# Value products of a chunk in one group, and queries projected two chunks ahead

## The chip, the cores and the metric

One core of a Trainium2 chip. The metric is the device time of the whole kernel in microseconds; smaller is better. Engines: PE is TensorE (PEld its weight loads), DVE is VectorE, ACT is ScalarE, POOL is GpSimd, SP is SyncE; a q behind a name means that engine's queue of instructions.

## The reference

A gated cross attention block followed by a gated mixture of experts, all in float32.

```python
x = x + tanh(g_xattn) * attention(layernorm(x), ctx, mask)   # x: 2048 x 256, ctx: 1601 x 256, 16 heads of 64
# q = ln(x) @ Wq, k = ctx @ Wk, v = ctx @ Wv; softmax(q k^T / 8, masked) @ v, then @ Wo
x = x + tanh(g_ffn) * moe(layernorm(x))                      # 8 experts, 2 chosen, hidden width 512
```

In the attention a key whose mask is false gets the lowest float. The mask of this input keeps keys among the last 401 alone: the kernel checks that, and then takes a path that computes those 401 keys only.

## The kernel before

The attention works on **chunks**: a chunk is 512 queries (four tiles of 128) and one pair of heads. There are 32 (CHUNKS), in four rounds of eight, and with eight pairs of heads a round covers one group of queries. A **duo** is one tile of 128 queries and the two heads of the pair. Each engine runs its own written-out list of **steps** n = 0, 1, 2, ...; step n belongs to duo n, and steps 4m to 4m+3 to chunk m. There are 128 duos, and some steps behind them for what lags. Inside an engine everything runs in the order in which it is written; engines meet only at semaphores.

What a duo goes through, with its lines:

- TensorE, scores (L1321): qT (64 rows per head) against kT, 401 keys, into two of the banks ps_s and ps_t. Up to step 23 one duo per step; from step 24 on (BURST) two duos together in every even step. Scores of duo d wait until VectorE has masked duo d-3 (d-2 before the bursts).
- VectorE, in step n: reciprocals of the sums of duo n-1 (`inverses`, L1056), in steps 4m+3 the residual of half an out projection (L1086), masking with minimum of duo n (L1067, two instructions), transposes of duo n-2 into blocksT (L1079), and some routing.
- ScalarE, in step n: copies that are due (below), routing, then the two exponentials of duo n (L692, each with a reading of its sum).
- GpSimd, in step n: scales the probabilities of duo n-1 (L567).
- SyncE, and ScalarE's queue: 16 transfers per chunk (12 and 4, L339) that regroup blocksT into probsT. They wait for the chunk's last transpose and for the value product of two chunks before.

Once per chunk:

- TensorE, queries (L1264): four records into the bank ps_a, in step 4m+1 for chunk m+1. ScalarE copies them into qT (two buffers) in step 4m+2, ahead of the exponentials (L656).
- TensorE, value product (L1348): chunk m-3 into the bank ps_o, on half of the array's columns for each head; records s = 0, 1 (`part` 0) in step 4m-1, s = 2, 3 (`part` 1) in step 4m. It waits for the landed probsT and for the copy of the former product. ScalarE copies it into oT in step 4m+1, ahead of that step's exponentials (L707).
- TensorE, out projection (L1358): half of two chunks, in step 4m+2, into ps_a. Before it TensorE waits for q_ready, since the queries lie in the same bank.
- The routing of one group of 512 tokens takes 30 stages, one per step, from step 47 on, again from step 79 and 111. Its transposes (L1287, stages 8 and 9), logits (L1295, stage 12) and counts (L1303, L1305, stage 17) go through TensorE into ps_a as well, and ScalarE copies them out (L676, L680, L686).

After the attention the experts run tile by tile (L1522, L1543, L1550); the change does not touch them.

Of the kernel before, what the change touches and what calls it, by code (L numbers as in the profile page):

```python
# [13 lines left out]
P = 128  # L14
# [7 lines left out]
HP = H // 2  # L22
GT = 4
GQ = GT * P
NR = NT // GT
CHUNKS = NR * HP
# [6 lines left out]
NS = 4  # L33
# [34 lines left out]
K_STEPS = {0: 2, 6: 3, 7: 4, 8: 5, 10: 6, 12: 7}  # L68
BURST = 24
XN_STEP = 20  # L70
LAST_WO = DUOS + 10
STEPS_FAST = DUOS + 12

# [6 lines left out]
def build(nc, x, ctxT, mask, g_xattn, g_ffn, Wq, Wk, Wv, Wo, WgT, W1T, W2T, W3T, out):  # L80
    with ExitStack() as ctx:
# [64 lines left out]
        with ExitStack() as attn:  # L146
            xnT = sb("xnT", [P, KT, S], F32, attn)
            wq_sb = sb("wq_sb", [P, KT, H * HD], F32, attn)

            with ExitStack() as fast:  # L150
                biases = sb("biases", [P, NT, LASTK], BF16, fast)
                kT = sb("kT", [P, HP, LASTK], F32, fast)
                qT = sb("qT", [P, 2, GQ], F32, fast)
# [47 lines left out]
        ps_o = psum("ps_o")  # L201
        ps_a = psum("ps_a")
# [12 lines left out]
        xnT_ps, xnT_ready = sem("xnT_ps"), sem("xnT_ready")  # L215
# [79 lines left out]
        def settled(eng):  # L295


            eng.wait_ge(w_in[0], 16)
            eng.wait_ge(w_in[1], 16)
            eng.wait_ge(wk1_in, 16)  # L300
            eng.wait_ge(wo_in, 16)
            eng.wait_ge(wv_in, 16)
            eng.wait_ge(g_in, 32)
            eng.wait_ge(pads_set, 2)
            eng.wait_ge(k_ready, 3)
            eng.wait_ge(xnT_ready, 2)
            eng.wait_ge(biases_ready, MASK_DMAS)
            eng.wait_ge(words_seen, MASK_DMAS)
            eng.wait_ge(mask_seen, MASK_DMAS)
            eng.wait_ge(q_ready, 2)  # L310
            eng.wait_ge(v_ps, PRE - 2)
            eng.wait_ge(v_ready, PRE - 3)
            eng.wait_ge(masked_ready, 2 * PRE)
            eng.wait_ge(probs_ready, 2 * PRE)
            eng.wait_ge(inv_ready, PRE - 1)
            eng.wait_ge(scaled, PRE - 1)
            eng.wait_ge(blocks_ready, PRE - 2)

        def wo_bank(g, half):
            return ps_s[2 + half] if g == CHUNKS // 2 - 1 else ps_a  # L320
# [324 lines left out]
        def _(act):  # L645
# [7 lines left out]

            def queries(c):
                act.wait_ge(q_ps, c + 1)
                act.copy(qT[:, c % 2, :], ps_a[:, :]).then_inc(q_ready, 1)  # L656

            def move_xnT(c):
                act.wait_ge(xnT_ps, c + 1)
# [50 lines left out]
            def step_of(n):  # L710
                if n == PRE:
                    gates_tanh()
                if 3 <= n < 3 + 2 * NS:
                    values(n - 3)
                if n - 1 in K_STEPS:
                    keys(K_STEPS[n - 1])
                if XN_STEP < n <= XN_STEP + 3:
                    move_xnT(2 * (n - XN_STEP))
                    move_xnT(2 * (n - XN_STEP) + 1)
                if n % 4 == 2 and n // 4 + 1 < CHUNKS:  # L720
                    queries(n // 4 + 1)
                if n % 4 == 1 and 0 <= n // 4 - 3 < CHUNKS:
                    outputs(n // 4 - 3)
                r, s = group_of(n)
                if r is not None:
                    routing(r, s)
                if n < DUOS:
                    exps(n)
                if n + 1 < MASK_DMAS:
                    mask_words(n + 1)  # L730
                if n % 4 in (2, 3) and 0 <= (n - 6) // 4 < CHUNKS:

                    c = (n - 6) // 4
                    if n == 6:
                        act.wait_ge(pads_set, 2)
                    act.wait_ge(blocks_ready, GT * (c + 1))
                    if c >= 2:
                        act.wait_ge(pv_ready, c - 1)
                    for g in (0, 1) if n % 4 == 2 else (2, 3):

                        for b in (2, 3) if c == CHUNKS - 1 else (3,):
                            regroup(act, c, g, b)
# [506 lines left out]
        def _(pe):  # L1249
# [11 lines left out]
            def queries(c):  # L1261
                i, p = c // HP, c % HP
                for k in range(KT):
                    mm = pe.matmul(ps_a[:, :], wq_sb[:, k, p * P:(p + 1) * P], xnT[:, k, i * GQ:(i + 1) * GQ],  # L1264
                                   start=(k == 0), stop=(k == KT - 1))
                mm.then_inc(q_ps, 1)

# [98 lines left out]
            def step_of(n):  # L1366
                if n == PRE - 1:
                    pe.wait_ge(flag_step, 5)
                    pe.matmul(ps_t[1][0:1, 0:1], ones[:, 0:1], rowflag[:, 0:1], start=True, stop=True).then_inc(flag_sum, 1)
                r, s = group_of(n)  # L1370
                if n < BURST:
                    scores(n)
                elif n % 2 == 0 and n < DUOS:
                    scores(n)
                    scores(n + 1)
                if 2 <= n < 2 + 2 * NS:
                    values(n - 2)
                if n in K_STEPS:
                    if K_STEPS[n] == 4:
                        pe.wait_ge(wk1_in, 16)  # L1380
                    keys(K_STEPS[n])
                if XN_STEP <= n < XN_STEP + 3:
                    if n == XN_STEP:
                        pe.wait_ge(k_ready, HP)
                    transpose_xn(2 * (n - XN_STEP) + 2)
                    transpose_xn(2 * (n - XN_STEP) + 3)
                if n % 4 == 1:

                    if halves_before(n):
                        pe.wait_ge(x2_ready, halves_before(n))  # L1390
                    if s == 10:
                        pe.wait_ge(rowsT_ready, 2 * r + 2)
                    if s == 14:
                        pe.wait_ge(logits_ready, r + 1)
                    if s == 18:
                        pe.wait_ge(counts_ready, r + 1)
                    if n // 4 + 1 == 4:
                        pe.wait_ge(w_in[1], 16)
                    if n // 4 + 1 == HP:
                        pe.wait_ge(xnT_ready, 2 * NR)  # L1400
                    if n // 4 + 1 < CHUNKS:
                        queries(n // 4 + 1)
                if n % 4 == 2 and 0 <= (n - 18) // 4 < CHUNKS:
                    pe.wait_ge(q_ready, min(n // 4 + 2, CHUNKS))
                    if n == 18:
                        pe.wait_ge(wo_in, 16)
                    if n == LAST_WO:
                        pe.wait_ge(masked_ready, 2 * DUOS)
                    out_projection((n - 18) // 8, (n - 18) // 4 % 2)
                    if n == LAST_WO:  # L1410
                        out_projection((n - 18) // 8, 1)
                if n % 4 == 3 and 0 <= (n - 11) // 4 < CHUNKS:
                    probs_v((n - 11) // 4, 0)
                if n % 4 == 0 and 0 <= (n - 12) // 4 < CHUNKS:
                    probs_v((n - 12) // 4, 1)
                if s in (8, 9, 12, 17):
                    pe.wait_ge(x2_ready, halves_before(n))
                    routing(r, s)
# [206 lines left out]
```

## Time and profile before

| | us |
|---|---|
| median of three timed runs | 641.75 (640.74 to 644.36) |
| the profiled execution, its own time | 643.77 |
| its span, from the first instruction to the last | 642.0 |
| TensorE busy in the span | 599.8 |
| VectorE busy | 403.9 |
| GpSimd busy | 308.5 |
| ScalarE busy | 272.2 |

The attention ends at about 410 us; the rest is the experts. A busy TensorE is not one at its peak, since its records overlap and their ends are modelled; the distance from the start of one group of records to the start of the next is the better price of a group.

### The profile page before, as it was taken

To read this page: it belongs to the slowest core of one execution; us is meant where nothing else is said; L and a number is where in the kernel's file an instruction comes from. 1 tells how busy PE (TensorE), PEld (TensorE's weight loads), DVE (VectorE), ACT (ScalarE), POOL (GpSimd) and SP (SyncE) were. 2 spreads that over 40 slices of the span, in tenths; PEclk is the share of its full clock that TensorE was granted. 3 is DMA by queue.
4 is the path that set the end of the run, shared out by engine and by line. 5 is a ranking of instruction groups with operands and counts; after the bars stand their busy time and mean duration, and the time that the engine had idled before them with its cause. 6 is when DMAs were issued, how large, how long until landed. Compare 5 with 4: busy or idle time off the path is not lost.

```text
span 642.0 us, 10818 instructions
## 1 busy us (share of the span) xinstructions
PE 599.8 (93%) x2850; PEld 336.5 (52%) x2851; DVE 403.9 (63%) x1233; ACT 272.2 (42%) x705; POOL 308.5 (48%) x270
## 2 busy tenths in 40 slices
PE   4899999999999999999999998469999999999993
PEld 2444455555555555554555563236666666656662
DVE  3579978898988888979888977124353322222221
ACT  2755666565565655556565652112321122222110
POOL 3643545555464697564796646202275322222221
PEclk9999999999999999999999998979999999999997
DMA  8944676777776788676786849689857544333322
GB/s 313 310 108 107 119 161 149 159 161 161 150 147 168 157 197 189 137 176 148 169 211 147 179 110 190 197 251 306 257 94 172 76 66 59 49 50 46 43 29 26
DMA packets 115889, 95.43 MB, mean 149 GB/s; under 512 B 38768, under 2 KB 109424, under 8 KB 115824
## 3 DMA queue, kind: packets, MB, share of 16 engines
q1 hardware_dynamic: 93264, 71.65, 46.5%
q10 hardware_dynamic: 15840, 14.07, 9.8%
q0 software_dynamic: 6720, 8.95, 8.3%
q8 instruction: 28, 0.46, 0.3%
q14 instruction: 37, 0.30, 0.2%
HBM read 27.72 MB, written 12.36 MB: 62 GB/s over the span
## 4 chain that ended last, share of the span: by engine, by line
PE 76%; DVE 8%; issue 4%; ACT 4%; DMA 3%; SPq 2%; ACTq 0%; POOLq 0%; POOL 0%; DVEq 0%
PE ps_s L1522 19%; PE ps_o L1348 13%; PE ps_o L1550 9%; PE ps_s L1321 9%; PE ps_a L1264 7%; PE ps_a L1358 7%; PE ps_t L1321 3%; DVE blocksT L1079 3%; DVE probs L1067 2%; PE ps_t L1543 2%; PE ps_o L1334 2%; ACT probs L692 2%; DMA w_sb<-W3T_dram 1%; PE ps_a L1295 1%; PE ps_t L1257 1%
## 5 line engine op out<-in xcount | busy, mean ns | idle before, releaser
L567 POOL TENSOR_TENSOR probs<-probs,inv_sum 128x802 f32<-128x802 f32 x128 | 195.0, 1524 | 146.2 <-DVE inv_sum L1056 145.1
L692 ACT ACTIVATE probs<-probs,neg_max 128x401 f32<-128x401 f32 x256 | 159.3, 624 | 122.4 <-DVE neg_max L1067 120.1
L1522 PE MATMUL ps_s<-w_sb,xgT 128*128 x288 | 139.0, 607 | 5.4 <-DVE xgT L1203 5.4
L1079 DVE STREAM_TRANSPOSE blocksT<-probs 128x832 f32<-128x832 f32 x128 | 133.1, 1040 | 0.7 <-POOL probs L567 0.7
L618 POOL DMA_INDIRECT out_dram<-yg,ids x36 | 56.1, 1558 | 157.9 <-DVE yg L1214 127.2
L1348 PE MATMUL ps_o<-probsT,v_sb 128*64 128x512 f32 x512 | 124.0, 607 | 3.4 <-DMA probsT<-blocksT 3.3
L1067 DVE CUSTOM_DVE_ANT_0 probs<-ps_s,biases 128x401 f32<-128x401 f32 x188 | 100.2, 571 | 34.9 <-PE ps_s L1321 33.8
L816 ACT COPY gatedT<-ps_t 128x512 f32<-128x512 f32 x36 | 21.1, 585 | 156.1 <-PE ps_t L1543 138.0
L1321 PEld LDWEIGHTS ps_s<-kT,qT 64*128 64x128 f32 x752 | 62.1, 186 | 40.7 <-issue 32.5
L1321 PE MATMUL ps_s<-kT,qT 64*128 64x201 f32 (+1 forms) x752 | 82.4, 345 | 0.7 <-ACT qT L656 0.7
L1198 DVE TENSOR_TENSOR gated<-ps_s,silu 128x512 f32<-128x512 f32 x36 | 24.8, 690 | 92.2 <-PE ps_s L1522 85.6
L1522 PEld LDWEIGHTS ps_s<-w_sb,xgT 128*128 128x128 f32 x288 | 53.0, 195 | 44.6 <-issue 43.0
L1550 PE MATMUL ps_o<-w_sb,gatedT 128*128 x288 | 68.1, 379 | 0.8 <-ACT gatedT L816 0.8
L1550 PEld LDWEIGHTS ps_o<-w_sb,gatedT 128*128 128x128 f32 x288 | 54.8, 190 | 23.8 <-issue 18.2
L1264 PE MATMUL ps_a<-xnT,wq_sb 128*128 128x512 f32 x128 | 63.1, 615 | 3.9 <-ACT rowsT L676 2.3
L1348 PEld LDWEIGHTS ps_o<-probsT,v_sb 128*64 128x64 f32 x512 | 31.5, 137 | 60.0 <-issue 55.5
L1358 PE MATMUL ps_a<-wo_sb,oT 128*128 128x256 f32 x240 | 60.6, 396 | 1.7 <-ACT qT L656 1.2
L1358 PEld LDWEIGHTS ps_a<-wo_sb,oT 128*128 128x128 f32 x240 | 43.6, 191 | 14.3 <-issue 6.0
L692 ACT ACTIVATION_READ_ACCUMULATOR probs<-probs,neg_max 128x1 f32 x256 | 48.0, 187 | 0.0
L1264 PEld LDWEIGHTS ps_a<-xnT,wq_sb 128*128 128x128 f32 x128 | 21.8, 189 | 38.4 <-issue 38.4
L1067 DVE CUSTOM_DVE_ANT_0 probs<-ps_t,biases 128x401 f32<-128x401 f32 x68 | 36.3, 571 | 8.2 <-PE ps_t L1321 8.0
L1214 DVE TENSOR_SCALAR yg<-ps_o,xw 128x256 f32<-128x256 f32 x36 | 17.4, 484 | 32.5 <-PE ps_o L1550 30.6
(147 smaller groups left out, 476.0 us busy)
## 6 DMA issues: line engine op xcount, KB each, us to landing
probsT<-blocksT SPq DMA_DIRECT2D x285, 96.0 KB
probsT<-blocksT SPq DMA_DIRECT2D x95, 128.0 KB
probsT<-blocksT ACTq DMA_DIRECT2D x99, 96.0 KB
xg_blocks<-x_regrouped SPq DMA_DIRECT2D x156, 32.0 KB
probsT<-blocksT ACTq DMA_DIRECT2D x33, 128.0 KB
w_sb<-W1T_dram SPq DMA_DIRECT2D x8, 512.0 KB, 4.4
w_sb<-W2T_dram SPq DMA_DIRECT2D x8, 512.0 KB, 5.5
w_sb<-W3T_dram SPq DMA_DIRECT2D x8, 512.0 KB, 7.2
```

The costliest lines, as they stand in the source:

```text
L567: pool.tensor_tensor(duo, duo, inv_sum[:, u:u + 2].unsqueeze(2).to_broadcast([P, 2, LASTK]), ALU.mult)\
L618: pool.indirect_dma_start(out=out, out_offset=bass.IndirectOffsetOnAxis(ap=ids[:, slot:slot + 1], axis=0), in_=yg[:, buf, :], in_offset=No ...
L692: act.activation(probs[:, b, 0:LASTK], probs[:, b, 0:LASTK], ACT.Exp, bias=neg_max[:, b:b + 1], scale=-1.0, accum_out=sum_exp[:, b:b + 1]) ...
L1067: dve.tensor_tensor_reduce(probs[:, b, 0:LASTK], scores_bank(u)[:, 0:LASTK], biases[:, tile, :], HD ** -0.5, 3e38, ALU.add, ALU.min, neg_m ...
L1079: dve.transpose(blocksT[:, c % 2, :, :, t * 32:(t + 1) * 32].rearrange("p c u n -> p u c n"), probs[:, u:u + 2, :].rearrange("p u (c n) -> ...
L1198: dve.tensor_tensor(gated[:, :], ps_s[1][:, :], silu[:, :], ALU.mult).then_inc(gated_ready, 1)
L1264: mm = pe.matmul(ps_a[:, :], wq_sb[:, k, p * P:(p + 1) * P], xnT[:, k, i * GQ:(i + 1) * GQ], start=(k == 0), stop=(k == KT - 1))
L1321: mm = pe.matmul(scores_bank(2 * d + odd)[:, k0:k1], qT[h0:h0 + HD, c % 2, t * P:(t + 1) * P], kT[h0:h0 + HD, c % HP, k0:k1], start=True, ...
L1348: mm = pe.matmul(ps_o[odd * HD:(odd + 1) * HD, :], v_sb[:, s, 2 * (c % HP) + odd, :], probsT[:, c % 2, s, :, odd, :], start=(s == 0), stop ...
L1358: mm = pe.matmul(wo_bank(g, half)[:, n * D:(n + 1) * D], oT[:, c % 4, t * P:(t + 1) * P], wo_sb[:, c % HP, :], start=(c == 2 * g), stop=(c ...
L1522: mm = pe.matmul(bank[:, :], xgT[:, buf, k, :], w_sb[:, bass.ds(expert, 1), (n * KT + k) * FH:(n * KT + k + 1) * FH].squeeze(1), start=(k ...
L1550: mm = pe.matmul(ps_o[:, 0:D], gatedT[:, k, :], w_sb[:, bass.ds(expert, 1), 2 * KT * FH + k * D:2 * KT * FH + (k + 1) * D].squeeze(1), sta ...
```

## The change

A new constant QUERIES_O = 4. Queries of chunks 0 to 3 are projected as before, in ps_a and in step 4m+1 for chunk m+1. Queries of chunk c >= 4 go to ps_o, the bank of the value products, in step 4m+3 for chunk c = m+2, behind a wait for the copy of the last value product. ScalarE copies them in step 4m+3, behind the exponentials. Both parts of a value product run in step 4m, behind the scores, and wait for the copy of the queries. The waits for the residual and for ScalarE's routing copies move from step 4m+1 to step 4m+2, behind the scores and ahead of the out projection, which no longer waits for q_ready.

```diff
--- before.py
+++ after.py
@@ -68,6 +68,7 @@
 K_STEPS = {0: 2, 6: 3, 7: 4, 8: 5, 10: 6, 12: 7}
 BURST = 24
 XN_STEP = 20
+QUERIES_O = 4
 LAST_WO = DUOS + 10
 STEPS_FAST = DUOS + 12
 
@@ -315,6 +316,9 @@
             eng.wait_ge(inv_ready, PRE - 1)
             eng.wait_ge(scaled, PRE - 1)
             eng.wait_ge(blocks_ready, PRE - 2)
+
+        def q_bank(c):
+            return ps_a if c < QUERIES_O else ps_o
 
         def wo_bank(g, half):
             return ps_s[2 + half] if g == CHUNKS // 2 - 1 else ps_a
@@ -653,7 +657,7 @@
 
             def queries(c):
                 act.wait_ge(q_ps, c + 1)
-                act.copy(qT[:, c % 2, :], ps_a[:, :]).then_inc(q_ready, 1)
+                act.copy(qT[:, c % 2, :], q_bank(c)[:, :]).then_inc(q_ready, 1)
 
             def move_xnT(c):
                 act.wait_ge(xnT_ps, c + 1)
@@ -717,7 +721,7 @@
                 if XN_STEP < n <= XN_STEP + 3:
                     move_xnT(2 * (n - XN_STEP))
                     move_xnT(2 * (n - XN_STEP) + 1)
-                if n % 4 == 2 and n // 4 + 1 < CHUNKS:
+                if n % 4 == 2 and n // 4 + 1 < QUERIES_O:
                     queries(n // 4 + 1)
                 if n % 4 == 1 and 0 <= n // 4 - 3 < CHUNKS:
                     outputs(n // 4 - 3)
@@ -726,6 +730,8 @@
                     routing(r, s)
                 if n < DUOS:
                     exps(n)
+                if n % 4 == 3 and QUERIES_O <= n // 4 + 2 < CHUNKS:
+                    queries(n // 4 + 2)
                 if n + 1 < MASK_DMAS:
                     mask_words(n + 1)
                 if n % 4 in (2, 3) and 0 <= (n - 6) // 4 < CHUNKS:
@@ -1261,7 +1267,7 @@
             def queries(c):
                 i, p = c // HP, c % HP
                 for k in range(KT):
-                    mm = pe.matmul(ps_a[:, :], wq_sb[:, k, p * P:(p + 1) * P], xnT[:, k, i * GQ:(i + 1) * GQ],
+                    mm = pe.matmul(q_bank(c)[:, :], wq_sb[:, k, p * P:(p + 1) * P], xnT[:, k, i * GQ:(i + 1) * GQ],
                                    start=(k == 0), stop=(k == KT - 1))
                 mm.then_inc(q_ps, 1)
 
@@ -1384,24 +1390,20 @@
                         pe.wait_ge(k_ready, HP)
                     transpose_xn(2 * (n - XN_STEP) + 2)
                     transpose_xn(2 * (n - XN_STEP) + 3)
-                if n % 4 == 1:
+                if n % 4 == 2:
 
                     if halves_before(n):
                         pe.wait_ge(x2_ready, halves_before(n))
-                    if s == 10:
+                    if s == 11:
                         pe.wait_ge(rowsT_ready, 2 * r + 2)
-                    if s == 14:
+                    if s == 15:
                         pe.wait_ge(logits_ready, r + 1)
-                    if s == 18:
+                    if s == 19:
                         pe.wait_ge(counts_ready, r + 1)
-                    if n // 4 + 1 == 4:
-                        pe.wait_ge(w_in[1], 16)
-                    if n // 4 + 1 == HP:
-                        pe.wait_ge(xnT_ready, 2 * NR)
-                    if n // 4 + 1 < CHUNKS:
+                if n % 4 == 1:
+                    if n // 4 + 1 < QUERIES_O:
                         queries(n // 4 + 1)
                 if n % 4 == 2 and 0 <= (n - 18) // 4 < CHUNKS:
-                    pe.wait_ge(q_ready, min(n // 4 + 2, CHUNKS))
                     if n == 18:
                         pe.wait_ge(wo_in, 16)
                     if n == LAST_WO:
@@ -1409,9 +1411,21 @@
                     out_projection((n - 18) // 8, (n - 18) // 4 % 2)
                     if n == LAST_WO:
                         out_projection((n - 18) // 8, 1)
-                if n % 4 == 3 and 0 <= (n - 11) // 4 < CHUNKS:
-                    probs_v((n - 11) // 4, 0)
+                if n % 4 == 3 and QUERIES_O <= n // 4 + 2 < CHUNKS:
+
+                    c = n // 4 + 2
+                    if c == QUERIES_O:
+                        pe.wait_ge(w_in[1], 16)
+                        pe.wait_ge(v_ready, 2 * NS)
+                    if c == HP:
+                        pe.wait_ge(xnT_ready, 2 * NR)
+                    if c > QUERIES_O:
+                        pe.wait_ge(oT_ready, c - QUERIES_O)
+                    queries(c)
                 if n % 4 == 0 and 0 <= (n - 12) // 4 < CHUNKS:
+
+                    pe.wait_ge(q_ready, min(n // 4 + 2, CHUNKS))
+                    probs_v((n - 12) // 4, 0)
                     probs_v((n - 12) // 4, 1)
                 if s in (8, 9, 12, 17):
                     pe.wait_ge(x2_ready, halves_before(n))
```

## Rows read from the trace of the kernel before

**Rows 1.** The page's head.

```profile
span 642.0 us, 10818 instructions
```

**Rows 2.** Windows: stretch, busy us (instructions) of each engine, clock, DMA share, GB/s.

```profile
102.20:155.60 53.40, 53.40 (x301) 28.61 (x300) 46.15 (x125) 31.98 (x90) 30.45 (x20) 1.00 0.74 161
155.60:214.40 58.80, 57.37 (x331) 31.89 (x330) 51.56 (x165) 33.51 (x96) 32.27 (x24) 1.00 0.70 155
```

**Rows 3.** Timeline, TensorE, one chunk: start us, length us, line, shapes, records.

```profile
214.38 1.63 PE L1321 MATMUL ps_s<-kT,qT 64*128 64x201 f32 x16
215.94 1.99 PE L1358 MATMUL ps_a<-wo_sb,oT 128*128 128x256 f32 x8
217.87 1.94 PE L1348 MATMUL ps_o<-probsT,v_sb 128*64 128x512 f32 x8
219.73 0.95 PE L1321 MATMUL ps_t<-kT,qT 64*128 64x201 f32 x8
...
221.29 1.94 PE L1348 MATMUL ps_o<-probsT,v_sb 128*64 128x512 f32 x8
223.16 1.98 PE L1264 MATMUL ps_a<-xnT,wq_sb 128*128 128x512 f32 x4
225.08 0.95 PE L1321 MATMUL ps_s<-kT,qT 64*128 64x201 f32 x8
```

**Rows 4.** Timeline, TensorE, values and queries one after the other.

```profile
34.53 1.98 PE L1334 MATMUL ps_o<-wv_sb,ctx_last 128*128 128x512 f32 x4
36.35 1.88 PE L1264 MATMUL ps_a<-xnT,wq_sb 128*128 128x512 f32 x4
```

**Rows 5.** Timeline, TensorE, 16 value records in one group.

```profile
385.53 3.65 PE L1348 MATMUL ps_o<-probsT,v_sb 128*64 128x512 f32 x16
```

**Rows 6.** Timeline, ScalarE, the same chunk as rows 3.

```profile
219.25 0.63 ACT L692 ACTIVATE probs<-probs,neg_max 128x401 f32<-128x401 f32 x1 [1.94 <-DVE neg_max L1067]
...
223.28 0.58 ACT L707 COPY oT<-ps_o 128x512 f32<-128x512 f32 x1 [0.59 <-PE ps_o L1348]
223.76 0.63 ACT L692 ACTIVATE probs<-probs,neg_max 128x401 f32<-128x401 f32 x1
```

**Rows 7.** Timeline, VectorE, the same chunk.

```profile
217.97 0.75 DVE L1086 SCALAR_TENSOR_TENSOR xs<-ps_a,tanh_g,xs 128x512 f32<-128x512 f32 x1 [0.46 <-PE ps_a L1358]
218.64 0.57 DVE L1067 CUSTOM_DVE_ANT_0 probs<-ps_s,biases 128x401 f32<-128x401 f32 x1
...
220.62 0.17 DVE L1056 RECIPROCAL inv_sum<-sum_exp 128x2 f32<-128x2 f32 x1
220.74 0.58 DVE L1067 CUSTOM_DVE_ANT_0 probs<-ps_t,biases 128x401 f32<-128x401 f32 x1
...
225.12 0.17 DVE L1056 RECIPROCAL inv_sum<-sum_exp 128x2 f32<-128x2 f32 x1 [0.24 <-ACT probs L692]
```

**Rows 8.** Timeline, ScalarE, a query copy behind its exponentials.

```profile
76.52 0.63 ACT L692 ACTIVATE probs<-probs,neg_max 128x401 f32<-128x401 f32 x1 [0.30 <-DVE neg_max L1067]
...
77.76 0.56 ACT L656 COPY qT<-ps_a 128x512 f32<-128x512 f32 x1
```

**Rows 9.** Timeline, TensorE, the out projection that waits for this copy.

```profile
78.38 1.99 PE L1358 MATMUL ps_a<-wo_sb,oT 128*128 128x256 f32 x8 [0.89 <-ACT qT L656]
```

**Rows 10.** Timeline, ScalarE, the copy of rowsT.

```profile
187.52 0.58 ACT L676 COPY rowsT<-ps_a 128x512 f32<-128x512 f32 x1
```

**Rows 11.** Timeline, TensorE, queries after the rowsT copy, scores of 122, logits.

```profile
188.25 1.96 PE L1264 MATMUL ps_a<-xnT,wq_sb 128*128 128x512 f32 x4 [0.77 <-ACT rowsT L676]
...
371.39 0.95 PE L1321 MATMUL ps_t<-kT,qT 64*128 64x201 f32 x8
...
376.75 1.95 PE L1295 MATMUL ps_a<-wg_sb,rowsT 128*128 128x8 f32 x16
378.63 0.95 PE L1321 MATMUL ps_s<-kT,qT 64*128 64x201 f32 x8
```

**Rows 12.** Windows, three stretches of VectorE's routing in steps 4m+2: their sum.

```profile
sum 1.93, PE 1.93 PEld 0.71 DVE 1.76 ACT 0.06 POOL 0.00; mean PE 0.64 PEld 0.24 DVE 0.59 ACT 0.02 POOL 0.00
```

**Rows 13.** Timeline, VectorE, masking of step 127.

```profile
388.30 0.56 DVE L1067 CUSTOM_DVE_ANT_0 probs<-ps_s,biases 128x401 f32<-128x401 f32 x1
```

## The prediction

> **What bounds the kernel now.** I read the page's head first, then the windows, then the timeline of one engine at a time over one chunk. The profiled execution has a span of 642.0 us [rows 1] and a time of its own of 643.77 us; the three timed runs have a median of 641.75 us. So 1.8 us lie around the span, the same before and after, and what I add to the span I add to the median too. The changed steps lie in the first 400 us. From 102.2 to 155.6 us, five chunks without routing, TensorE is busy in all 53.40 us, VectorE in 46.15 us, and the clock is at its full level [rows 2]. The next five chunks, with the routing of one group, take 58.8 us, and TensorE is idle in 1.4 us of them [rows 2]. So a chunk costs what TensorE has queued: 10.7 us. VectorE has 9.2 us of work per chunk, so its slack is only 1.5 us, and it matters where in the chunk that slack lies.
>
> Rows 3 show one chunk on TensorE, each group's price being the distance to the next start: scores of two duos (steps 4m+2, 4m+3) 1.56 us, out projection 1.93, first half of a value product 1.86, scores (steps 4m+4, 4m+5) 1.56, second half 1.87, queries 1.92: together 10.70.
>
> **What the change saves on TensorE.** The order becomes scores, out projection, queries, scores, value product (16 records). Two of the six changes of matrix shape in a chunk fall away.
> - Value product: two groups of 8 cost 1.86 + 1.87 = 3.73. The one place where 16 such records already follow each other lasts 3.65 [rows 5] where 8 last 1.94, and a group's start-to-start is 0.07 under its length [rows 3], so 3.58. Saved: 0.15.
> - Out projection and queries, both on the whole array: in rows 4 four records of 512 columns cost 1.82 from start to start where the next group has the same shape, 0.10 under the 1.92 of rows 3, and the queries behind them last 1.88 instead of 1.98 [rows 3, 4]. So each neighbour gains 0.10: 1.83 and 1.82.
>
> Queue of a chunk, waits aside: 1.56 + 1.83 + 1.82 + 1.56 + 3.58 = 10.35, which is 0.35 less than now. The Trainium skill, "TensorEngine Tiling (Array Packing)", Key Properties, says that changing the tiling mode drains the array; taken alone, the rule makes this change a plain gain, which is the first rival below. The rows agree that a switch costs time, about 0.1 us on either side of it.
>
> **What it adds: a loop through ScalarE and VectorE.** Two facts of the program order meet.
> First, the output copy (L707) of chunk m-3 stands on ScalarE in step 4m+1 ahead of that step's exponentials. It waits for the whole value product. Now that product ends 1.87 us after the scores of step 4m+1; it will end 3.58 after them. VectorE's step 4m+2 begins with the reciprocals (L1056) of step 4m+1, ahead of the masking. Now there are 1.92 us of queries between the product's end and the scores of 4m+2, which hide all this: product end 223.16, copy 223.28, exponential 223.76, reciprocal 225.12 [rows 3, 6, 7], while the scores of the next duo only begin at 225.08. Afterwards nothing stands between.
> Second, TensorE's value product in step 4m+4 must wait for ScalarE's query copy, which stands behind the exponentials of step 4m+3, because the queries lie in the values' bank. Those exponentials stand behind VectorE's masking of 4m+3, and this behind the residual (L1086).
>
> I put the product's end, which is the start of scores 4m+2, at 0 and follow the loop:
> - output copy 0.12, exponentials of 4m+1 at 0.60 (+0.48), reciprocal 1.96 (+1.36) [rows 6, 7]; masking of 4m+2 at 2.08 (+0.12, as from 220.62 to 220.74) [rows 7].
> - Masking to the next reciprocal takes 1.98 (218.64 to 220.62): 4.06. The exponentials of 4m+2 need as long, so there is no room between. The residual follows at about 4.2. Its matmul would have allowed it at 1.56 + 2.03 = 3.59 (215.94 to 217.97), so the loop has overtaken it [rows 3, 7].
> - Residual to masking of 4m+3, 0.67 (217.97 to 218.64): 4.87. Exponentials 0.61 later (219.25): 5.48 [rows 6, 7]. From an exponential pair to the query copy right behind it 1.24 (76.52 to 77.76): 6.72 [rows 8]. From that copy's start to TensorE's start 0.62 (77.76 to 78.38) [rows 8, 9], or 0.73 as in the copy at 187.52 and the queries at 188.25 [rows 10, 11]: 7.34 to 7.45. Where the reciprocal and the residual follow each other without a gap, some 0.1 less. I take 7.33, with 7.28 and 7.45 as the ends.
>
> TensorE alone would start the product at 1.56 + 1.83 + 1.82 + 1.56 = 6.77. It waits 0.56, and the chunk becomes 7.33 + 3.58 = 10.91, against 10.69 or 10.70 now: **+0.22 us per chunk** (+0.16 to +0.34). The scores behind the wait feed VectorE, which is not hungry there: its own work runs from 4.87 to about 11 and then pauses until 12.9. What is queued behind the wait is the product itself and, behind it, the scores of 4m+6; both pass their delay round the loop. The waited-for loop acts at steps 4m+4 for m = 6 to 29, the pairs of scores: 24 chunks, **+5.3** (3.8 to 8.2).
>
> **Steps 11 to 25, single scores.** The projection for chunk 4 comes in addition into step 11, and from then on each is one chunk earlier; the last chunks have one less. I walked this part with the same prices. The extra projection is 1.82. In step 16 the product waits for the query copy behind the exponentials of step 15, where VectorE also normalises, which costs some 3 us; VectorE idles under the 3.6 us group; most is given back, since TensorE had waited 0.89 us in step 18 for the query copy [rows 9] and takes the later steps without the projection. I get the scores of step 26 at +2.1 us, from +1 to +3.5. The load of the second half of Wq and the last value copy, for which step 11 now waits, were waited for in steps 11 and 13 before and are long there.
>
> **Routing.** Now a round of routing adds 58.8 - 53.4 = 5.4 us to five chunks [rows 2], with waits for the copy of rowsT of 0.77 us [rows 11]. The change puts these waits behind a pair of scores, where they are covered. Afterwards a round adds what lies in the loop: VectorE's routing in steps 4m+2, 1.93 us in a round [rows 12]; the transposes and the copy of step 56, 0.6 + 0.1; the logits of step 59, 1.88 (376.75 to the next scores), less the 0.56 of waiting that they fill: 1.3; the counts 0.2. That is 4.1. The third round is only partly inside (I give it 0.2 less). In all **-2.4** (-4 to 0).
>
> **End of attention.** From the scores of step 122 to the masking of step 127 it takes 16.9 us now [rows 11, 13]. Without a projection the waits for it are gone; VectorE, with its own 2.0 us of routing, bounds this part. The same walk gives 15.9: **-1.0** (-2 to 0). What follows (transposes, regrouping transfers, last products, experts' loads) hangs on that masking and shifts along. The regrouping transfers start up to 1 us later in a chunk, because they wait for the product's end, but they are needed at its next start but one, and I cost them at nothing; if they were late, the product would wait for them, not for the queries.
>
> **Sum.** +5.3 + 2.1 - 2.4 - 1.0 = +4.0 us: 645.8 us against 641.75 (647.8 against the profiled 643.77), 0.6% slower.
>
> **Rivals.**
> 1. *The switches fall away and nothing waits.* For it: the savings are in the rows, TensorE is the bound, the copy of the queries has a chunk of lead over the scores. The tiling rule cited above points here. It needs the product to start at 6.77 in each chunk, so the loop would have to be 0.56 shorter, for instance if the exponentials of 4m+1 did not stand behind the output copy. Then 24 x -0.35 = -8.4, with the other terms (+2.1 - 2.4 - 1.0) 632 us. The point from which it decides is a wait of 0.35 per chunk, where the steady part is zero. Chance 0.10.
> 2. *The wait eats just the saving.* The loop is 0.2 shorter than I sum it, early steps and end cancel: 640 to 643 us. Chance 0.22.
> 3. *The loop is longer.* ScalarE's queue also issues regrouping transfers between the exponentials of 4m+2 and 4m+3, of 0.6 us mostly and sometimes far longer; each added 0.3 us in every chunk gives 24 x 0.3 = +7 and 653 us. It is against it that the exponentials wait for VectorE there anyway (219.25 comes 0.6 after the masking, at once) [rows 6, 7]. Chance 0.10.
> 4. *A landing is late.* The product needs the regrouped blocks two chunks after their last transpose; should it wait, I put it at 650 us. Chance 0.03.
>
> My forecast has 0.55; its own range is 643 to 650. About 0.5% (3.2 us) is what a measurement of this kernel can tell from no change. My forecast lies just above that bound, so part of it is "same". Faster by more than that: 0.13 (rival 1 and a little of 2). Within: 0.29. Slower: 0.58. The range leaves out most of rival 1 and the far end of 3: 639 to 651.
>
> **What would show it.** Right: in a steady chunk the 16 value records start about 0.56 us after the scores before them end, the wait named is ScalarE's qT copy; the chunk repeats at 10.9; the reciprocal comes 1.96 after the product's end, and VectorE pauses about 1.8 us before it; queries cost 1.8; L1264 waits no longer for rowsT. Wrong: products that start without a gap and a chunk of 10.35 (rival 1); product waits that name the transfers (rival 4); exponentials of 4m+3 that start well over 0.6 after their masking (rival 3); or an early part that does not lose 2 us.

## The result, and the profile after

| | before | changed | |
|---|---|---|---|
| median of the timed runs | 642.54 us (4 runs) | 650.14 us (4 runs) | ratio 1.0119, interval 1.0088 to 1.015 |
| the profiled execution, its own time | 643.77 | 650.01 | +6.24 |
| its span | 642.0 | 648.3 | |
| value product waits in a steady chunk | none | 0.50 us | |
| a steady chunk | 10.70 | 10.85 | +0.15 |

The kernel became 1.2% slower: +7.6 us by the medians, +6.24 between the two profiled executions. The terms below are taken from the latter. In the table the wait of the product is counted from the start of the scores before it plus their price of 1.56 us; the timeline's own idle time, 0.43 us, counts from the modelled end of the last record.

The head of the profile's page for the changed kernel (span, then the busy time of each engine):

```profile
span 648.3 us, 10810 instructions
...
PE 593.6 (92%) x2850; PEld 342.0 (53%) x2851; DVE 402.0 (62%) x1233; ACT 269.7 (42%) x705; POOL 308.9 (48%) x270
```

One steady chunk on TensorE, in the columns of [rows 3]; L1327, L1364, L1270 and L1354 are now the scores, the out projection, the queries and the value product:

```profile
138.55 0.95 PE L1327 MATMUL ps_t<-kT,qT 64*128 64x201 f32 x8
...
140.11 1.99 PE L1364 MATMUL ps_a<-wo_sb,oT 128*128 128x256 f32 x8
141.94 1.88 PE L1270 MATMUL ps_o<-xnT,wq_sb 128*128 128x512 f32 x4
143.75 0.95 PE L1327 MATMUL ps_s<-kT,qT 64*128 64x201 f32 x8
...
145.81 3.65 PE L1354 MATMUL ps_o<-probsT,v_sb 128*64 128x512 f32 x16 [0.43 <-ACT qT L660]
149.39 1.63 PE L1327 MATMUL ps_s<-kT,qT 64*128 64x201 f32 x16
```

Out projection 1.83 (140.11 to 141.94), queries 1.81, product 3.58 (145.81 to 149.39), as the savings in [rows 3 to 5] had it. But the pair of scores of 4m+4 and 4m+5, begun at 143.75, is over at 145.31 (1.56 us later), and the product begins at 145.81, released by the copy of qT. From 138.55 to 149.39 this chunk takes 10.84 us; most steady chunks take 10.85.

The same chunk on ScalarE (output copy, exponentials of 4m+1, exponentials of 4m+3, query copy) and on VectorE (reciprocals and masking at its start, residual, masking of 4m+3), which answer to [rows 6, 7]:

```profile
138.66 0.59 ACT L711 COPY oT<-ps_o 128x512 f32<-128x512 f32 x1 [2.12 <-PE ps_o L1354]
139.15 0.63 ACT L696 ACTIVATE probs<-probs,neg_max 128x401 f32<-128x401 f32 x1
...
143.95 0.63 ACT L696 ACTIVATE probs<-probs,neg_max 128x401 f32<-128x401 f32 x1 [1.37 <-DVE neg_max L1073]
...
145.19 0.56 ACT L660 COPY qT<-ps_o 128x512 f32<-128x512 f32 x1
```

```profile
140.51 0.17 DVE L1062 RECIPROCAL inv_sum<-sum_exp 128x2 f32<-128x2 f32 x1 [1.77 <-ACT probs L696]
140.63 0.58 DVE L1073 CUSTOM_DVE_ANT_0 probs<-ps_t,biases 128x401 f32<-128x401 f32 x1
...
142.70 0.73 DVE L1092 SCALAR_TENSOR_TENSOR xs<-ps_a,tanh_g,xs 128x512 f32<-128x512 f32 x1
143.34 0.57 DVE L1073 CUSTOM_DVE_ANT_0 probs<-ps_s,biases 128x401 f32<-128x401 f32 x1
```

The loop can be read off. The product before ended at 138.55; then come the output copy at 138.66, exponentials 139.15, reciprocal 140.51 (VectorE was idle for 1.77 us before it, for ScalarE's exponentials), masking 140.63, residual 142.70, masking 143.34, exponentials 143.95, query copy 145.19, product 145.81.

The early steps, TensorE (scores of step 16, value product, scores of steps 17 and 18), and the clock in three stretches around them:

```profile
70.94 0.95 PE L1327 MATMUL ps_s<-kT,qT 64*128 64x201 f32 x8
74.73 5.17 PE L1354 MATMUL ps_o<-probsT,v_sb 128*64 128x512 f32 x16 [2.84 <-ACT qT L660]
79.83 1.63 PE L1327 MATMUL ps_s<-kT,qT 64*128 64x201 f32 x16
```

```profile
66.00:70.00 4.00, 3.51 (x29) 2.46 (x28) 2.99 (x9) 1.92 (x5) 0.18 (x1) 1.00 0.00 0
70.00:74.70 4.70, 1.89 (x11) 0.82 (x9) 4.70 (x15) 3.14 (x9) 2.86 (x2) 0.97 0.93 203
74.70:79.80 5.10, 5.07 (x16) 1.43 (x16) 2.33 (x8) 1.33 (x4) 3.05 (x2) 0.69 0.86 149
```

The product waits 2.84 us for the query copy. In the 5.1 us behind it the granted clock is 0.69: 0.50 from 74.7 to 77.4 us and 1.00 from 78.3 on, so a mean over a part at 1.2 GHz and a part at 2.4. So 16 records take 5.10 us (74.73 to 79.83) instead of 3.58.

The end of the attention, TensorE (out projection of step 122, logits of step 123):

```profile
378.18 1.99 PE L1364 MATMUL ps_a<-wo_sb,oT 128*128 128x256 f32 x8
381.54 1.95 PE L1301 MATMUL ps_a<-wg_sb,rowsT 128*128 128x8 f32 x16 [1.37 <-DVE xs L1092]
```

The logits wait 1.37 us for VectorE's residual.

Where the 6.24 us lie, by the starts of the scores (steps 6, 26, 122), of the first masking of step 127, and the end:

| stretch | before | changed | difference |
|---|---|---|---|
| start to step 6 (nothing changed there) | 38.16 | 37.66 | -0.50 |
| step 6 to 26 | 64.01 | 68.35 | +4.34 |
| step 26 to 122 | 269.22 | 270.60 | +1.38 |
| step 122 to masking of 127 | 16.91 | 17.23 | +0.32 |
| from there to the end | 253.72 | 254.42 | +0.70 |

In the stretch from step 26 to 122 two effects work against each other. Its 24 chunks cost a good 0.15 us more each, 3.7 in all, and the rounds of routing cost less than before: chunk by chunk, the first round adds 4.0 us to its chunks instead of 5.3 and the second 4.0 instead of 5.1. What is left is +1.38, so most of the loss, 4.34 us, lies in the early steps.

### The profile page after: what moved, and what is told of

Its sections match the earlier page's. It is cut to its first block, busy times and chain, and to the rows that moved or that the text cites. A ratio compares the mean times of both kernels' runs of the same rounds, so it can differ in the third digit from the quotient of the medians.

```text
span 648.3 us, 10810 instructions
## 1 busy us (share of the span) xinstructions
PE 593.6 (92%) x2850; PEld 342.0 (53%) x2851; DVE 402.0 (62%) x1233; ACT 269.7 (42%) x705; POOL 308.9 (48%) x270
## 4 chain that ended last, share of the span: by engine, by line
PE 64%; ACT 10%; DVE 10%; issue 5%; DMA 4%; ACTq 4%; SPq 2%; POOLq 0%; POOL 0%; DVEq 0%
PE ps_s L1536 18%; PE ps_o L1354 17%; PE ps_o L1564 10%; ACT probs L696 7%; PE ps_s L1327 4%; DVE blocksT L1085 4%; DVE probs L1073 4%; ACTq L343 4%; PE ps_t L1557 3%; PE ps_o L1270 2%; PE ps_o L1340 2%; PE ps_a L1364 2%; ACT oT L711 2%; DMA w_sb<-W3T_dram 1%; PE ps_t L1263 1%
## 5 line engine op out<-in xcount | busy, mean ns | idle before, releaser
L1354 PE MATMUL ps_o<-probsT,v_sb 128*64 128x512 f32 x512 | 121.2, 617 | 19.9 <-ACT qT L660 13.4
L1327 PE MATMUL ps_s<-kT,qT 64*128 64x201 f32 (+1 forms) x752 | 82.2, 345 | 1.2 <-ACT qT L660 0.7
L1327 PEld LDWEIGHTS ps_s<-kT,qT 64*128 64x128 f32 x752 | 62.1, 186 | 37.3 <-issue 21.4
L1354 PEld LDWEIGHTS ps_o<-probsT,v_sb 128*64 128x64 f32 x512 | 35.4, 141 | 87.4 <-issue 66.8
L1364 PE MATMUL ps_a<-wo_sb,oT 128*128 128x256 f32 x240 | 59.7, 391 | 0.3 <-ACT counts L690 0.3
L1270 PE MATMUL ps_o<-xnT,wq_sb 128*128 128x512 f32 x112 | 53.0, 596 | 0.0
L711 ACT COPY oT<-ps_o 128x512 f32<-128x512 f32 x32 | 18.7, 586 | 75.4 <-PE ps_o L1354 67.9
L1364 PEld LDWEIGHTS ps_a<-wo_sb,oT 128*128 128x128 f32 x240 | 43.1, 189 | 12.3 <-issue 7.7
L1062 DVE RECIPROCAL inv_sum<-sum_exp 128x2 f32<-128x2 f32 x128 | 20.7, 162 | 37.0 <-ACT probs L696 36.8
```

The costliest lines, as they stand in the source:

```text
L711: act.copy(oT[:, c % 4, :].rearrange("p (t b n) -> p t b n", t=GT, b=4), ps_o[:, :].rearrange("p (b t n) -> p t b n", b=4, t=GT)).then_inc ...
L1270: mm = pe.matmul(q_bank(c)[:, :], wq_sb[:, k, p * P:(p + 1) * P], xnT[:, k, i * GQ:(i + 1) * GQ], start=(k == 0), stop=(k == KT - 1))
L1327: mm = pe.matmul(scores_bank(2 * d + odd)[:, k0:k1], qT[h0:h0 + HD, c % 2, t * P:(t + 1) * P], kT[h0:h0 + HD, c % HP, k0:k1], start=True, ...
L1354: mm = pe.matmul(ps_o[odd * HD:(odd + 1) * HD, :], v_sb[:, s, 2 * (c % HP) + odd, :], probsT[:, c % 2, s, :, odd, :], start=(s == 0), stop ...
L1364: mm = pe.matmul(wo_bank(g, half)[:, n * D:(n + 1) * D], oT[:, c % 4, t * P:(t + 1) * P], wo_sb[:, c % HP, :], start=(c == 2 * g), stop=(c ...
```

## The experiments

The theory: in a steady chunk the loop through the output copy and the query copy sets the period, and before the bursts the wait for the query copy, with the slow clock behind it, makes the loss. The rivals: the query copy alone; VectorE's own work; the additional projection; the long group as such. Unless it is said otherwise, each edit is on the changed kernel.

**1. Output copy behind the exponentials** (in steps 4m+1)

```diff
-                if n % 4 == 1 and 0 <= n // 4 - 3 < CHUNKS:
-                    outputs(n // 4 - 3)
...
                 if n < DUOS:
                     exps(n)
+                if n % 4 == 1 and 0 <= n // 4 - 3 < CHUNKS:
+                    outputs(n // 4 - 3)
```

> The changed kernel, but in steps 4m+1 ScalarE makes the copy of the value product behind the exponentials, not ahead of them. Loop theory (the wait at the product is the loop output copy, exponentials, reciprocal, masking, residual, masking, exponentials, query copy): its first link is cut, the masking of 4m+2 comes 1 us after its scores, the product starts at 6.7 to 6.8 instead of 7.26 after the start of scores 4m+2, and a steady chunk takes 10.35 instead of 10.85. Over 24 chunks some 10 us less than the changed kernel: span 636 to 640. Rival, the query copy alone sets the wait (it stands behind the exponentials of 4m+3, whatever comes before): the product still starts near 7.26 and the chunk stays at 10.85, span 648. The early part, with its wait of 2.8 us in step 16, stays in both.

Measured: 642.2 us against 643.05, ratio 0.9990 (0.9965 to 1.0014); span 640.5, 7.8 under the changed kernel. A steady chunk takes 10.35 and its product starts without a wait (143.47 is the second duo of scores):

```profile
137.49 0.95 PE L1327 MATMUL ps_t<-kT,qT 64*128 64x201 f32 x8
...
143.47 0.85 PE L1327 MATMUL ps_t<-kT,qT 64*128 64x201 f32 x8
144.25 3.65 PE L1354 MATMUL ps_o<-probsT,v_sb 128*64 128x512 f32 x16
```

The masking of 4m+2 follows its scores at once again (VectorE; idle for the scores, not for ScalarE):

```profile
138.47 0.58 DVE L1073 CUSTOM_DVE_ANT_0 probs<-ps_t,biases 128x401 f32<-128x401 f32 x1 [0.72 <-PE ps_t L1327]
```

The edit touched nothing near the query copy, so "the query copy alone" falls. From step 26 to 122 it gains 7.6 us, less than the 10 expected: five chunks with routing still take 57.37 us, and so the span stays just above the 636 to 640 expected. Step 6 to 26 takes 69.14 us, 0.8 more than in the changed kernel: the product of step 16 waits 2.38 us and runs at the full clock, but the out projection of step 18 now waits 1.92 us for the output copy.

**2. Query copy ahead of the exponentials** (in steps 4m+3)

```diff
+                if n % 4 == 3 and QUERIES_O <= n // 4 + 2 < CHUNKS:
+                    queries(n // 4 + 2)
                 if n < DUOS:
                     exps(n)
-                if n % 4 == 3 and QUERIES_O <= n // 4 + 2 < CHUNKS:
-                    queries(n // 4 + 2)
```

> The changed kernel, but in steps 4m+3 ScalarE makes the query copy ahead of the exponentials. Loop theory: the last link is cut, although the output copy still delays the masking of 4m+2 to 2.08; the product starts at 6.8 without a wait, the chunk takes 10.35. The wait of step 16 goes as well, and with it the drop of the clock in the product behind it (granted 0.69 from 74.7 to 79.8 us). Span 632 to 637. Rival, the copies themselves or VectorE are the bound: the exponentials of 4m+3 come later by the copy (0.6), and the chunk stays at 10.7 or more, span 645 or more.

Measured: 636.75 us against 643.05, ratio 0.9886 (0.9857 to 0.9916), with experiment 9 the fastest of the kernels; span 635.8. A chunk 10.35, and no wait at the product:

```profile
133.11 0.95 PE L1327 MATMUL ps_t<-kT,qT 64*128 64x201 f32 x8
...
139.09 0.85 PE L1327 MATMUL ps_t<-kT,qT 64*128 64x201 f32 x8
139.87 3.65 PE L1354 MATMUL ps_o<-probsT,v_sb 128*64 128x512 f32 x16
143.45 0.78 PE L1327 MATMUL ps_s<-kT,qT 64*128 64x201 f32 x6
```

The exponentials of 4m+3 come 0.4 us later and the masking of 4m+2 is still at 2.08 after the product's end; neither costs anything once TensorE does not wait for them. Step 6 to 26 takes 64.72 instead of 68.35, step 26 to 122 261.30 instead of 270.60. At the end of the attention, from step 122 to the masking of 127, 1.6 us are given back (18.87 instead of 17.23): the logits of step 123 wait 1.37 us as in the changed kernel, but here the granted clock is 0.54 in the 3.7 us behind their records.

**3. Old order up to step 25**, new order from the queries of chunk 8 (step 27) on

```diff
-QUERIES_O = 4
+QUERIES_O = 8
...
+                if n % 4 == 3 and n < BURST and n >= 11:
+                    probs_v((n - 11) // 4, 0)
...
-                    probs_v((n - 12) // 4, 0)
+                    if n > BURST:
+                        pe.wait_ge(q_ready, min(n // 4 + 2, CHUNKS))
+                        probs_v((n - 12) // 4, 0)
                     probs_v((n - 12) // 4, 1)
```

(With it the early waits for x2_ready and q_ready of the kernel before.)

> The changed kernel, but up to step 25 the order of the kernel before: value products in two halves, queries one chunk ahead in ps_a with their waits; the new order begins with the queries of chunk 8 in step 27. Theory that the early steps cost 4.3 us by themselves (one more projection, a wait of 2.8 us and the slow clock behind it): scores of step 26 at the time of the kernel before (102.2), a steady chunk still 10.85, span 643.5 to 645. Rival, the early loss is made good later because VectorE bounds (the projection must be done at some time): span 646 or more.

Measured: 646.63 us against 643.05, ratio 1.0052 (1.003 to 1.0074). From step 6 to 26 64.00 as before the change, a steady chunk 10.85, from 26 to 122 270.09. The early loss goes and is not made good later. The span, 641.3, is below the expected range; 1.6 us of the difference to the changed kernel are the start, where step 6 comes at 36.08 instead of 37.66, in lines that the edit does not touch, and the profiled execution is the fastest of its runs (643.05).

**4. The group alone**, on the kernel before: both halves in step 4m, queries as they were

```diff
-                if n % 4 == 3 and 0 <= (n - 11) // 4 < CHUNKS:
-                    probs_v((n - 11) // 4, 0)
                 if n % 4 == 0 and 0 <= (n - 12) // 4 < CHUNKS:
+                    probs_v((n - 12) // 4, 0)
                     probs_v((n - 12) // 4, 1)
```

> The kernel before with one part of the change: both halves of the value product in step 4m, queries where they were (step 4m+1, bank ps_a), with their waits. Loop theory: the queries stand between the product's end and the scores of 4m+2 and cover the output copy; no loop; a steady chunk 10.69 - 0.15 = 10.55. 25 chunks give -3.7, the early steps may give up to 1 back: span 638 to 640. Rival, one long group starves VectorE also here: chunk 10.7 or more, span 642 or more.

Measured: 648.16 us against 643.05, ratio 1.0070 (1.0047 to 1.0092): a miss. The steady chunk is 10.55, as expected, and there is no loop. The time came out as the rival had it, but not by its cause: step 26 to 122 takes 274.74 us against 269.22 in the kernel before, while its steady chunks are shorter. The loss is in the chunks with routing: out projection, then transposes; out projection, then logits, scores and product:

```profile
176.57 1.99 PE L1358 MATMUL ps_a<-wo_sb,oT 128*128 128x256 f32 x8 [0.24 <-ACT qT L656]
180.15 0.66 PE L1287 MATMUL ps_a<-ident,rows 128*128 128x128 f32 x4 [1.58 <-DVE xs L1086]
```

```profile
190.75 1.99 PE L1358 MATMUL ps_a<-wo_sb,oT 128*128 128x256 f32 x8
193.59 1.95 PE L1295 MATMUL ps_a<-wg_sb,rowsT 128*128 128x8 f32 x16 [0.84 <-DVE xs L1086]
195.47 2.64 PE L1321 MATMUL ps_s<-kT,qT 64*128 64x201 f32 x16
198.04 4.28 PE L1348 MATMUL ps_o<-probsT,v_sb 128*64 128x512 f32 x16
```

```profile
193.50:195.40 1.90, 1.81 (x16) 1.81 (x16) 1.90 (x6) 1.34 (x4) 0.42 (x1) 1.00 0.87 211
195.40:198.04 2.64, 2.64 (x18) 2.16 (x18) 1.44 (x7) 0.81 (x3) 1.52 (x1) 0.60 0.97 265
198.04:202.30 4.26, 4.26 (x19) 1.28 (x17) 4.05 (x15) 0.71 (x4) 1.52 (x1) 0.85 0.12 32
```

The first half of the product had stood between the out projection and the routing, which uses the same bank and waits for VectorE's residual. Without it TensorE waits 1.58 and 0.84 us, and behind these waits and the 0.77 us for rowsT the clock falls: scores 2.57 us instead of 1.56, product 4.21 instead of 3.58. The other two rounds have the same waits and no such slow stretch.

**5. More in the loop**: one column copied on ScalarE between output copy and exponentials

```diff
                 if n % 4 == 1 and 0 <= n // 4 - 3 < CHUNKS:
                     outputs(n // 4 - 3)
+                    act.copy(spare[:, n // 4 - 3:n // 4 - 2], ident[:, 0:1])
```

(`spare` is a new small buffer that nothing reads; its declaration is left out here.)

> The changed kernel with one small copy more on ScalarE (one column, some 0.2 us) between the output copy and the exponentials of step 4m+1. Its result is used by nobody. Loop theory: what is added at this place comes out in full in the period, since each link of the loop is tight: 10.85 + 0.2 = 11.05 in a steady chunk, product at 7.46 instead of 7.26, some 5 us on the span. Rival, the loop has slack at this place: 10.85 stays.

Measured (one run, 652.7 us): the copy costs less than I thought. It moves the exponentials from 0.60 to 0.69 after the product's end. The product starts at 7.36 instead of 7.26 and the chunk takes 10.94 instead of 10.85:

```profile
139.73 0.95 PE L1329 MATMUL ps_t<-kT,qT 64*128 64x201 f32 x8
...
147.09 3.65 PE L1356 MATMUL ps_o<-probsT,v_sb 128*64 128x512 f32 x16 [0.52 <-ACT qT L661]
150.67 1.63 PE L1329 MATMUL ps_s<-kT,qT 64*128 64x201 f32 x16
```

0.09 put in, 0.09 came out: the loop is tight at this link. This is read from the chunks; the time of the whole kernel says less, since the early product and the end of the attention ran longer at 1.2 GHz than in the changed kernel.

**6. Query copy first, early steps only** (the edit of experiment 2 for n < BURST)

> The changed kernel, with the query copy ahead of the exponentials in steps 11 to 23 only; from step 27 on behind them as in the change. Theory that most of the early loss is the wait of 2.8 us in step 16 and the half clock of the product behind it: scores of step 26 some 3.6 us earlier against the first ones than in the changed kernel, chunks of 10.85 behind it, span 644.5 to 645. Rival, the early loss is the additional projection (1.9 us) and the starved VectorE: less than 2 us are won, span 646.5 or more.

Measured: 645.35 us against 642.91, ratio 1.0054 (1.0034 to 1.0074), span 644.4. Step 6 to 26 takes 64.70, 3.65 less than in the changed kernel, while the chunks behind stay at 10.85. The same place as in the early rows above:

```profile
70.87 0.95 PE L1329 MATMUL ps_s<-kT,qT 64*128 64x201 f32 x8
72.67 3.65 PE L1356 MATMUL ps_o<-probsT,v_sb 128*64 128x512 f32 x16 [0.85 <-ACT qT L660]
76.26 1.63 PE L1329 MATMUL ps_s<-kT,qT 64*128 64x201 f32 x16
```

The wait is 0.85 instead of 2.84 and the product takes 3.59 instead of 5.10: 2.0 and 1.5 us, which is nearly all of the gain. The 0.7 us that stay over the 64.01 of before are all that the new order still costs there: the additional projection and the wait of 0.85, less what the grouping and the shorter projections save.

**7. Experiments 1 and 3 together**

> Output copy behind the exponentials, and the old order up to step 25 (the two edits that were each made alone before). If the two losses are separate, their gains add: span of the first (640.5) less some 4.5 us, 635.5 to 637, ratio to the kernel before about 0.991. If VectorE has become the bound instead, 639 or more.

Measured: 637.99 us against 642.91, ratio 0.9934 (0.9908 to 0.9959), span 636.7. The two gains add: 64.50 and 263.10 us in the two stretches.

**8. The group except where the routing needs the half**, on the kernel before

```diff
-                if n % 4 == 3 and 0 <= (n - 11) // 4 < CHUNKS:
+                if n % 4 == 3 and s in (8, 12):
                     probs_v((n - 11) // 4, 0)
                 if n % 4 == 0 and 0 <= (n - 12) // 4 < CHUNKS:
+                    if group_of(n - 1)[1] not in (8, 12):
+                        probs_v((n - 12) // 4, 0)
                     probs_v((n - 12) // 4, 1)
```

> The kernel before with the product in one group, except in the chunks in which the routing's transposes or logits run in step 4m+3: there the first half stays ahead of them, as before. Theory that the grouping alone was slower only since the out projection's residual, for which the routing in the same bank waits, was covered by that half (wait of 0.84 us before the logits, then scores and product at a lower clock): no such waits, a steady chunk at 10.54, no slow stretch near 196 us, span 637 to 640. Rival, the group starves others in the chunks with routing anyway: span 643 or more.

Measured: 640.17 us against 642.91, ratio 0.9959 (0.9937 to 0.9981), span 636.8, just under the 637 to 640 expected. Step 26 to 122: 267.07 instead of 274.74 in experiment 4 and 269.22 in the kernel before, with a steady chunk of 10.54. The half product stands again between the out projection and the logits, and nothing waits:

```profile
189.14 1.99 PE L1358 MATMUL ps_a<-wo_sb,oT 128*128 128x256 f32 x8
191.07 1.94 PE L1348 MATMUL ps_o<-probsT,v_sb 128*64 128x512 f32 x8
192.93 1.95 PE L1295 MATMUL ps_a<-wg_sb,rowsT 128*128 128x8 f32 x16
```

From 186 to 202 us the granted clock is 1.00. So the loss of experiment 4 was the uncovered wait for the residual and what followed from it.

**9 and 10. The best parts together**: experiments 2 and 3; and 1, 2 and 3

> Query copy ahead of the exponentials in steps 4m+3, and the order of the kernel before up to step 25. The first alone has 261.3 us from the scores of step 26 to those of 122 (before: 269.2), the second 64.0 us from step 6 to step 26 (the first alone: 64.7). If both add: chunk 10.35, span some 0.7 us under the 635.8 of the first alone, apart from the few us by which the start and the tail differ from kernel to kernel; ratio 0.986 to 0.990. If not, 0.990 or more.

> The same with the output copy behind the exponentials as well. In a steady chunk both loops are cut already, so it stays at 10.35. In chunks with routing VectorE's masking of 4m+2 no longer waits for the output copy, which may win up to 1 us in each of three rounds over the query copy alone (56.6 us for five chunks with routing); rival, the output copy then comes late for the out projection of step 4m+2 where VectorE is behind, and what is won there is lost (57.4 us as with the output copy alone).

Measured: 636.9 us against 642.96, ratio 0.9917 (0.9889 to 0.9944), and 638.71, ratio 0.9943 (0.9921 to 0.9965). The 64.01 us up to step 26 are reached by the first, and with 261.41 from 26 to 122 the parts add, but the time does not tell it from experiment 2 (0.9886, 0.9857 to 0.9916). The output copy behind the exponentials brings nothing more, it costs: 263.97 us from 26 to 122 against 261.41, and 57.02 us for the first five chunks with routing against 56.56. So the rival of that expectation holds; the two medians alone, whose intervals overlap, would not show it.

## Why the prediction was right, and where it was not

It forecast slower, by the loop, with 645.8 us and a range of 639 to 651; 650.14 lies in the range, but just outside the forecast's own 643 to 650. The loop is there as described. But that the sum came this near is in part luck, since its errors offset each other: the chunks were given 1.6 us too much, the early steps and the end of the attention 2.2 and 1.3 us too little. By its steps:

- **Savings on TensorE, 0.35 a chunk.** Right: with the wait gone a chunk takes 10.35 (experiments 1 and 2). The rule of the Trainium skill cited there ("TensorEngine Tiling (Array Packing)", Key Properties) agrees with the trace: two changes of mode less, and 0.35 us less.
- **The loop.** Right link by link; its events after the product's end, predicted and measured: exponentials 0.60 and 0.60, reciprocal 1.96 and 1.96, masking 2.08 and 2.08, residual 4.2 and 4.15, masking 4.87 and 4.79, exponentials 5.48 and 5.40, query copy 6.72 and 6.64, product 7.33 and 7.26. Cutting either end of it removes it, and lengthening it lengthens the chunk by the same.
- **+0.22 a chunk, +5.3 in all.** Measured +0.15, or 3.7 in 24 chunks. The residual starts 0.09 us behind the reciprocal, where the sum had some 0.14, and the masking 0.64 behind the residual, where it had 0.67. That makes the 0.07 us; the start of the product, 0.62 behind its copy, came at the lower of the two values for it.
- **Routing, 4.1 us in a round.** Right in size. Five chunks with routing take 58.66 us, five without 54.24, and the chunk behind them 10.44, 0.4 less than a steady one, so 4.0. The whole term, forecast at -2.4, measures -2.3: step 26 to 122 costs +1.4, of which the chunks are +3.7. The terms gave +5.3 - 2.4 = +2.9; the gap is in the chunks.
- **Steps 11 to 25, +2.1.** This term failed: +4.3. The wait of about 3 us was foreseen (2.84), but the step said that most is given back. It was not: in experiment 6 a wait 2.0 us shorter and a product 1.5 us shorter made the stretch 3.65 shorter. And the product behind the wait ran in part at 1.2 GHz, 1.5 us that stood in no term. How often the clock falls there is open (see below).
- **End of attention, -1.0.** This step failed: +0.3. It walked from the out projection to the logits without a wait. Before, the half product covered the wait for the residual in the bank that they share; now the logits wait 1.37 us, which is about the 1.3 that the term was off. That the wait makes the difference is read from the trace here; an edit showed it only for the same gap in experiment 4, by experiment 8. The same omission made me expect a gain in experiment 4. The routing's transposes in steps 4m+3 have the queries as cover, and wait 0.25 us in each round. The queries no longer wait for rowsT, as forecast.
- **What follows shifts along.** +0.7 was measured from the masking of 127 to the end. The last product waits 4.71 us for its transfers (3.30 before) and then takes 6.43 us instead of 3.65, with a granted clock of 0.52 in that stretch; before, the slow clock fell on the product ahead of it. Among the twelve kernels this stretch varies from 252.3 to 254.6 us, so I don't assign it to the change.

The last product, TensorE:

```profile
410.12 6.43 PE L1354 MATMUL ps_o<-probsT,v_sb 128*64 128x512 f32 x16 [4.71 <-DMA probsT<-blocksT]
```

The two medians differ by 7.6 and the profiled executions by 6.2, within the interval.

## What to carry to other kernels

When work is moved on the bottleneck engine, list for each gap that it leaves what it had been covering: here 1.92 us of queries had stood over the 1.96 us that it takes from the product's end through ScalarE to VectorE's next reciprocal, and half a product had covered a wait for a bank. A saving per chunk is real only if the longest loop through the other engines is shorter than the new queue; add that loop up in program order, because one copy ahead of or behind a pair of exponentials decided between 1.2% slower and 1.1% faster. And look first where the copy stands that releases the bottleneck engine.

## What the runs showed of the hardware

A wait of TensorE can cost again behind its end. After 2.84 us of waiting the granted clock was 0.69 over the next 5.1 us, and the pairs of the product's records (one per head), which otherwise follow each other at 0.43 us, followed at 0.85 to 0.91 until the clock was back; with a wait of 0.85 us at the same place it stayed at 1.00.

But the length of the wait alone did not decide it. At that same place, experiment 1 waited 2.38 us and its product took 3.59 us, at a granted clock of 1.00, and experiment 5 waited 2.85 us and had a product of 6.47 us instead of 5.10:

```profile
74.39 3.65 PE L1354 MATMUL ps_o<-probsT,v_sb 128*64 128x512 f32 x16 [2.38 <-ACT qT L660]
```

```profile
74.25 6.54 PE L1356 MATMUL ps_o<-probsT,v_sb 128*64 128x512 f32 x16 [2.85 <-ACT qT L661]
```

In experiment 4 waits of 0.77 and 0.84 us within 8 us were followed by the slow clock in one round of routing out of three. Experiments 1 and 7 have the same order of work at the end of the attention and the same waits there, 0.91 and 0.84 us; the scores and the product of step 124 behind them took 6.79 us in the first and 5.14 in the second:

```profile
378.93 4.63 PE L1354 MATMUL ps_o<-probsT,v_sb 128*64 128x512 f32 x16
```

```profile
374.04 3.65 PE L1354 MATMUL ps_o<-probsT,v_sb 128*64 128x512 f32 x16
```

From step 122 to the masking of 127 it takes 18.27 us in experiment 1 and 16.91 in 7. So a comparison of two profiled executions can move by 1.4 us by the clock alone; what decides which one gets the slow clock stays open here. The Trainium skill, "TensorE: Matmul & The Clock Gate", What's actually happening, names two states, of 1.2 and 2.4 GHz. The trace agrees: in slices of 0.9 us the product behind the wait of 2.84 us stands at 0.50, 0.50, 0.50, 0.77 and 1.00, so the values between the two are means over a change.

A change of the array's shape costs about 0.1 us on either side of it (1.92 against 1.82 us for four records of 512 columns). Two changes less gave 0.35 us in a chunk.
